# Other chunks for the work that stands beside the experts' chunks in an eight-core vision-tower kernel

### What does this kernel compute?

```python
# state-space layer, its last part
h  = 0.5 * (out_f + layernorm(x + out_b, ln_b_g, ln_b_b))
ff = gelu(h @ ffn_w1.T + ffn_b1) @ ffn_w2.T + ffn_b2
y  = layernorm(h + ff, ln_ff_g, ln_ff_b)

# mixture of experts, on x = layernorm(h + y)
probs = softmax(x.mean(axis=1) @ router_w.T)
vals, idx = top_k(probs, 2)
vals = vals / vals.sum(axis=-1, keepdims=True)
expert_weights = einsum('bk,bke->be', vals, pw[idx])
hid   = gelu(einsum('bsd,edf->ebsf', x, W1) + b1, approximate=False)
out_e = einsum('ebsf,efd->ebsd', hid, W2) + b2
y     = einsum('be,ebsd->bsd', expert_weights, out_e)

# spectrum, on q = layernorm(h + y)
q_ft = rfft(q, axis=1)          # 64 modes are kept, weighted and turned back
```

### What was edited?

Only the tables change: the same parts run on the same engines, in the same order among themselves in nearly all cases, but before other chunks. `project`, `var_b`, `up` and so on are the last pair's output projection, its variance, the FFN's first matmuls; ROUTES_PE and ROUTES_DVE give (batch, part) of the routing; SPECTRUM_PE and SPECTRUM_ACT give (0: centring or squares, 1: variance or its copy; pair).

```diff
-ROUTES_PE = {(0, 5): (1, 0), (1, 5): (1, 1), (1, 10): (1, 2), (2, 5): (2, 0), (2, 14): (2, 1), (3, 0): (2, 2)}
-ROUTES_DVE = {(0, 6): (1, 0), (0, 11): (1, 1), (0, 13): (1, 2), (0, 15): (1, 3), (1, 1): (1, 4), (1, 6): (1, 5),
-              (1, 11): (1, 6), (1, 13): (1, 7), (1, 15): (1, 8), (2, 4): (2, 0), (2, 7): (2, 1), (2, 8): (2, 2),
-              (2, 9): (2, 3), (2, 10): (2, 4), (2, 13): (2, 5), (2, 15): (2, 6), (3, 0): (2, 7), (3, 3): (2, 8)}
+ROUTES_PE = {(0, 7): (1, 0), (1, 7): (1, 1), (1, 10): (1, 2), (2, 3): (2, 0), (2, 15): (2, 1), (3, 0): (2, 2)}
+ROUTES_DVE = {(0, 7): (1, 0), (0, 11): (1, 1), (0, 14): (1, 2), (0, 15): (1, 3), (1, 3): (1, 4), (1, 5): (1, 5),
+              (1, 11): (1, 6), (1, 13): (1, 7), (1, 14): (1, 8), (2, 3): (2, 0), (2, 7): (2, 1), (2, 8): (2, 2),
+              (2, 11): (2, 3), (2, 12): (2, 4), (2, 13): (2, 5), (2, 15): (2, 6), (3, 0): (2, 7), (3, 4): (2, 8)}
-TAIL_PE = {(0, 4): "project", (0, 6): "var_b", (0, 13): "up", (1, 0): "up_more", (1, 2): "down", (1, 4): "var_ff",
+TAIL_PE = {(0, 6): "project", (0, 9): "var_b", (0, 14): "up", (1, 0): "up_more", (1, 1): "down", (1, 2): "var_ff",
            (1, 11): "center", (1, 14): "var_x"}
-TAIL_ACT = {(0, 5): "squares_b", (0, 8): "root_b", (0, 14): "gelus", (1, 2): "squares_ff", (1, 5): "root_ff",
-            (1, 12): "squares_x", (1, 14): "root_x", (2, 8): "exp"}
-TAIL_POOL = {(0, 6): "norm_b", (1, 4): "norm_ff", (1, 13): "norm_x"}
-TAIL_DVE = {(0, 9): "half_sum", (1, 7): "residual", (2, 0): "sums"}
+TAIL_ACT = {(0, 6): "squares_b", (0, 8): "root_b", (0, 14): "gelus", (1, 0): "squares_ff", (1, 3): "root_ff",
+            (1, 13): "squares_x", (1, 14): "root_x", (2, 8): "exp"}
+TAIL_POOL = {(0, 7): "norm_b", (1, 2): "norm_ff", (1, 13): "norm_x"}
+TAIL_DVE = {(0, 8): "half_sum", (1, 7): "residual", (1, 15): "sums"}
-SPECTRUM_PE = {(2, 6): (0, 0), (2, 11): (1, 0), (3, 0): (0, 1), (3, 4): (1, 1), (3, 12): (0, 2), (3, 15): (1, 2)}
-SPECTRUM_ACT = {(2, 7): (0, 0), (2, 12): (1, 0), (3, 1): (0, 1), (3, 5): (1, 1), (3, 13): (0, 2), (3, 15): (1, 2)}
+SPECTRUM_PE = {(2, 11): (0, 0), (2, 13): (1, 0), (2, 14): (0, 1), (3, 1): (1, 1), (3, 12): (0, 2), (3, 14): (1, 2)}
+SPECTRUM_ACT = {(2, 11): (0, 0), (2, 12): (1, 0), (2, 14): (0, 1), (3, 6): (1, 1), (3, 12): (0, 2), (3, 14): (1, 2)}
```

### What did one profiled run look like?

One profiled execution on the slowest core, in us unless ns is written; L12 is line 12 of the kernel. 1 busy time (PEld: TensorE's weight loads), 2 busy tenths in 40 slices (PEclk: granted clock), 3 DMA queues, 4 the chain that ended last, 5 costly groups with the idle time before them and its releaser, 6 DMA issues. The chain is left out here.

```text
span 680.1 us, 7064 instructions; the slowest of 8 cores (666.6 to 680.1 us)
## 1 busy us (share of the span) xinstructions
PE 552.0 (81%) x2071; PEld 327.2 (48%) x2071; DVE 519.2 (76%) x683; ACT 418.2 (61%) x725; POOL 384.4 (57%) x269
## 2 busy tenths in 40 slices
PE   2970988979999799799789869968478898879846
PEld 1530544535554354445345435434245777768644
DVE  1116799898778767987987899998988677989713
ACT  2374675687477746756766866865544677655713
POOL 2706679489753966685496597397534324334101
PEclk9995889998887788778979889888998897989988
DMA  8317052133406101500610510520002920000031
GB/s 231 119 56 207 1 131 79 53 100 93 126 0 145 48 0 45 128 20 2 143 47 1 141 52 1 140 67 0 1 0 98 329 68 1 1 0 1 0 94 48
DMA packets 13413, 47.98 MB, mean 71 GB/s; under 512 B 1638, under 2 KB 5547, under 8 KB 12478
## 3 DMA queue, kind: packets, MB, share of 16 engines
q1 hardware_dynamic: 12238, 46.73, 24.6%
q10 hardware_dynamic: 1136, 0.79, 0.4%
HBM read 45.46 MB, written 2.06 MB: 70 GB/s over the span
## 5 line engine op out<-in xcount | busy, mean ns | idle before, releaser
L1728 POOL TENSOR_TENSOR mb_rings<-scan 128x788 f32<-128x788 f32 x128 | 228.3, 1802 | 55.1 <-DVE mb_rings L1812 54.4
L1413 PE MATMUL mb_ps<-mb_rings,ident 128*128 128x394 f32 x512 | 221.4, 560 | 0.0
L1812 DVE TENSOR_TENSOR_SCAN mb_rings<-mb_ps,mb_rings 128x788 f32<-128x788 f32 x106 | 189.9, 1792 | 22.6 <-POOL mb_rings L1728 11.3
L1560 ACT ACTIVATE mb_ps<-scan,neg_a 128x394 f32<-128x394 f32 x212 | 117.0, 584 | 105.3 <-DVE mb_rings L1812 88.4
L1823 DVE TENSOR_TENSOR mb_rings<-mb_rings,mb_ps 128x788 f32<-128x788 f32 x128 | 122.0, 953 | 25.8 <-PE mb_ps L1401 13.2
L1413 PEld LDWEIGHTS mb_ps<-mb_rings,ident 128*128 128x128 f32 x512 | 109.3, 218 | 64.7 <-issue 42.1
L1401 PE MATMUL mb_ps<-mb_bc,sel 96*128 96x394 bf16 x128 | 47.8, 374 | 73.6 <-DVE mb_rings L1823 63.1
L1401 PEld LDWEIGHTS mb_ps<-mb_bc,sel 96*128 96x128 bf16 x128 | 12.8, 100 | 125.8 <-DVE mb_rings L1823 99.9
L1215 POOL TENSOR_TENSOR ex_gl<-mb_rings,ex_gh 128x394 fp32r<-128x394 f32 x31 | 35.5, 1144 | 62.1 <-ACT ex_gh L1209 62.1
L1812 DVE TENSOR_TENSOR_SCAN mb_rings<-scan,mb_rings 128x788 f32<-128x788 f32 x22 | 49.3, 2243 | 0.4 <-POOL mb_rings L1728 0.4
L1194 ACT ACTIVATE mb_rings<-mb_ps,cols 128x394 f32<-128x394 f32 x64 | 35.5, 584 | 9.9 <-PE mb_ps L1144 9.8
(11 more groups left out here) (297 smaller groups left out, 1029.7 us busy)
## 6 DMA issues: line engine op xcount, KB each, us to landing
scan<-b_rows SPq DMA_DIRECT2D x32, 788.0 KB, 6.7
scan<-in_modes_w SPq DMA_DIRECT2D x4, 2048.0 KB
tk_pix<-in_pixels SPq DMA_DIRECT2D x2, 1176.0 KB, 11.2
late_pix<-in_pixels SPq DMA_DIRECT2D x2, 1176.0 KB, 5.7
mw<-in_moe_w SPq DMA_DIRECT2D x2, 1024.0 KB
tk_taps<-in_taps SPq DMA_DIRECT2D x1, 1024.0 KB
out<-fi_res SPq DMA_DIRECT2D x4, 197.0 KB, 2.5
by_mode<-mx_rows SPq DMA_DIRECT2D x2, 256.0 KB, 2.3
```

What stands on the lines that cost most here:

```text
L1413: mm = nc.tensor.matmul(y_ps[:, half, 0:T], S.ident[:], hc[:, k % RING, half], start=False, stop=(k == NS - 1))
L1560: return nc.scalar.activation(out, dt[:, d, half], ACT.Exp, scale=S.neg_a[:, d, half, k:k + 1])
L1728: nc.gpsimd.tensor_tensor(db[:, k % RING], dtx[:, d], bs[:, k].unsqueeze(1).to_broadcast([P, 2, T]), ALU.mult).then_inc(s.db.sem, 1)
L1812: nc.vector.tensor_tensor_scan(hst[:, k % RING].rearrange("q h t -> q (h t)"), decays.place(S, (n, d, k)), db[:, k % RING].rearrange("q h ...
```

### How fast was the old version?

| what | value |
|---|---|
| median of 3 runs | 687.25 us (685.74 to 687.84) |
| the profiled execution's own time | 681.88 us |
| span of its slowest core (core 1) | 680.1 us |
| spans of its eight cores | 666.6 to 680.1 us |
| PE busy in the span | 552.0 us (81%) |
| VectorE (DVE) busy | 519.2 us (76%) |
| ScalarE (ACT) busy | 418.2 us (61%) |
| GpSimd (POOL) busy | 384.4 us (57%) |

### What did the forecast say?

No engine was taken as full in the experts' stretch; gaps, where one engine holds up others, were to close. Terms -3.5 + 1 + 0.5 = -2 us took 687.25 to about 685 us, range 680 to 689.

### What happened to the run time?

The kernel now needs 1.5% less time.

The kernel after takes 676.54 us in the median (675.21 to 681.33) against 686.71 us for the kernel before in the same comparison: a ratio of 0.9845 (0.9829 to 0.9862), faster by 1.55%. The profiled executions, 681.88 and 675.37 us, are 6.5 us apart, and their slowest cores, 680.1 and 673.5 us, 6.6 us.

The account below looks back on a forecast made before the run.

Parts of the forecast that it names:

- the first norm: At the last pair's variance: TensorE's 1.48 us wait for ScalarE's squares goes, with slow matmuls after it; gain 3.5 us.
- the second batch's routing: TensorE's 1.46 us wait for VectorE's choice gets tighter, its distance three chunks instead of four; cost 1 us.
- the FFN's squares: On ScalarE, now a chunk ahead of the matmuls they read; TensorE runs some three chunks ahead, so cost only 0.5 us.
- the spectrum's parts: The moved spectrum parts were taken as neutral, with no term in the sum.
- The mechanism: At the first norm: variance three chunks behind the projection instead of two, projection two chunks later, so TensorE's wait should go.
- the first of three such drops: Matmuls after the first norm's wait run at 0.53 us instead of 0.34; about 1 us of these should go.

### Why was the prediction wrong?

The prediction was 685 us, 680 to 689, as the sum of a gain of 3.5 us at the first norm and costs of 1 us at the second batch's routing and 0.5 us at the FFN's squares, with the spectrum's parts at nothing. 676.54 us were measured, against 686.71 for the kernel before. The direction was right. (A chunk (n, c) is chunk c of the 16 of image pair n; the stage is the stretch of all 64 chunks on one core, counted from its first matmul.) The step that failed is the rest of the sum, behind the first norm: the parts beside pair 1's chunks stood in it as a cost of 0.5 us, with nothing for the half clock that TensorE was on there, and the second batch as a cost of 1 us. Both are gains. On core 0 of the first chip, pair 1's sixteen chunks became 1.4 us shorter and pair 2's 2.2 us.

**The main cause.** The parts beside pair 1's chunks (FFN matmuls, FFN norm, last norm, routing) carry most of the gain that was repeated on a second chip: with these alone put back, the kernel took 0.9991 (0.9980 to 1.0003) of the time before there, where the whole change gave 0.9938 (0.9918 to 0.9958), so 3.6 of 4.2 us went. They act through TensorE's clock. Before, ScalarE's two table loads of 1.28 us around the FFN's inverse root stood ahead of chunk (1, 5). TensorE, four chunks ahead because there are four banks, waited 1.87 us for that GELU at (1, 9) and 0.46 us for VectorE, and was then on half clock: matmuls of 0.34 us took 0.53, a granted clock of 0.81 over eight chunks, which took 17.6 us. After, the block stands ahead of (1, 3), the wait is 0.88 us (at (1, 7)), the clock stays at 1.00 behind it on all cores, and the same eight chunks take 14.0 us. That the clock and not the wait costs these 3 us was shown twice. With nine matmuls that nothing reads issued into that wait of the kernel before, and all its parts at their places, the eight chunks took 14.5 us. And in the run with pair 1's parts put back, two cores with the same wait (1.86 and 1.87 us) took 107.4 us for the stage at little half clock and 111.6 us at much.

**How far the clock carries it.** Not all the way. The new places of pair 1's parts are slower in themselves: at full clock its sixteen chunks take 29.3 us with them, and 27.8 with the old places and the long wait filled. They pay because they avoid 3.0 us of half clock. With TensorE's idle time filled at (1, 9) and at two places of pair 2, the kernel before ran its whole stage at a granted clock of 1.00 on two cores, and the stage still took 110.3 us there, against 112.3 without and 107.2 in the kernel after. So by filling, the clock is worth 2.0 us of the stage's 5.2 (the added matmuls may cost something themselves). The rest lies at the first norm (1.4 us) and in pairs 2 and 3 (3.2), less the 1.5 us that pair 1's new places cost. The 3.6 us found by putting pair 1's parts back hold a wait of 2.24 us, and half clock behind it, that neither kernel has: the sums were late for the second batch's routing, which stayed at its new chunk.

**The first norm, counted as 3.5 us.** The mechanism held, the size was read from one core. On the profiled core 1 the variance waited 1.48 us and half clock followed; that core's chunk (1, 0) came at 27.0 us of the stage and comes at 23.2 on the slowest core after, 3.8 us earlier. On core 0 the same wait was 0.57 us, no half clock followed, and the gain is 1.4 us (24.5 to 23.1). Core 1 ended only 1.3 us behind the next slowest core, so its larger gain could not all reach the time. With the first norm alone put back on the second chip, the stage was 1.2 us longer and the time the same (ratio 0.9937 (0.9921 to 0.9953) against 0.9938), so there it is no measurable part of the time.

**The second batch, counted as a cost of 1 us.** In the stage it had the wrong sign. The distance between VectorE's choice and TensorE's transposition did shrink from four chunks to three, but VectorE's third, fourth and fifth routing parts, in a row before chunks (2, 8) to (2, 10), now stand before (2, 8), (2, 11) and (2, 12). TensorE's wait for VectorE's low parts at (2, 13), 1.47 us, went, and that for the choice fell from 1.46 to 0.74 us. With these places and the spectrum's put back alone, the kernel took 0.9955 (0.9941 to 0.9969), 1.1 us more than with the whole change, which the intervals don't fully separate; pair 2's chunks took 30.1 us instead of 28.5. Most of that is the waits: a core of the kernel after with as much half clock there took 29.0 us.

**The spectrum's parts, taken as neutral.** They were only moved together with the second batch, so their worth stays untested by itself. They are not free of waits: ahead of chunk (2, 13) TensorE now waits 1.80 us for ScalarE's squares of the spectrum.

**The FFN's squares, counted as 0.5 us.** The wait is there, 1.00 us of ScalarE for TensorE. What pair 1's parts cost together up to chunk (1, 8) is larger: that chunk comes at 38.5 us of the stage, and at 36.3 with them put back, 2.2 us. A part of this is that the wait for ScalarE's table loads now falls ahead of that chunk and not behind it. It is the price that the next eight chunks pay back.

**What was overlooked.** The windows over 560 to 580 us of the kernel before, on the slowest core, granted 0.84 and 0.82, and its timeline showed routing matmuls of 2.65 us there. The prediction looked at the first of three such drops and put 1 us on it, and took the others as given, though the parts around them were being moved. The last norm's squares, now one chunk ahead of their variance instead of two, brought a new wait of 1.85 us, which stood in no term; on the second chip three of eight cores fell to half clock behind it, and their eight chunks took 15.5 us instead of 14.0.

**What stays open.** On the first chip the medians differ by 10.2 us, on the second by 4.2 by the ratio. Of the 10.2, 6.6 are seen between the slowest cores of the two profiled executions: there the stage took 115.2 us with three half-clock stretches, and 107.0 with none, a difference of 8.2 us, of which a later start and a longer end give back 1.6. The timed executions of the kernel before were 4.8 us above its profiled one, and no trace shows why. Two cores of that profile had granted clocks of 0.77 to 0.78 from pair 2 on, and the part behind the chunks took some 48 us there and 44 on the others; whether the timed executions had more of this is not shown.

### What carries over to other kernels?

Where an interleaved stage leaves TensorE short waits, look at the granted clock behind each of them before costing the wait itself: here waits of 1.87 and 0.46 us led to 3 us more in the matmuls after them. A part that stops another engine (a table load, a block of small operations) is placed so that TensorE's waits don't fall close together, and its cost is read on several cores, since one core's drop may be its own. Keeping TensorE busy at one place is worth less at the end than at the place (3.0 us there, 1.3 in the time): TensorE came earlier to pair 2, waited 2.00 us for VectorE there and fell to half clock at that place. Putting a group of parts back can bring a wait that neither kernel had, so the trace of such a run is read for new waits before its time is credited to the group.

### What did the runs show of the hardware that was not expected?

- Waits well below the length of the drop were enough: 1.87 and 0.46 us, with 0.8 us of matmuls between them, were followed by half clock for 6.8 us on core 0 (564.1 to 571.0 us of its span). Such a pair was followed by half clock on all 16 cores that had it in the traces (eight of the kernel before, eight of the run with pair 1's parts put back); on two of them it set in between the two waits. With the first wait filled by matmuls and the 0.46 us left, none of 16 cores fell there. A wait of 1.85 us without a second one close by, in the kernel after and the runs that keep its last norm, was followed by half clock on 4 of 32 cores, and a pair of 0.88 and 0.46 us on none.
- The same program with the same waits had granted clocks of 0.86, 0.94 and 1.00 on one core and 0.75, 0.87 and 0.89 on its neighbour over the same chunks, in one execution, and stages of 107.4 and 111.6 us.
